# Query and key splits in a fused attention kernel: the first two bf16 parts cast by ScalarE, the rest subtracted straight from PSUM

## The diff under test

The copy of the fp32 product into QR goes. ScalarE casts the first part straight from PSUM at the slot of the product, VectorE subtracts it from PSUM one slot later and writes the rest to QR, ScalarE casts the second part from QR another slot later, and GpSimd makes only the last subtraction. The pad mask (half 2, rows 64 to 127) is read from PSUM as well, ahead of the subtraction. MISC is given back by the subtraction (`q_rest`) in place of the copy (`q_out`), and the wait for the reuse of QR (`q3`) moves from ScalarE to VectorE.

```diff
@@ -525,17 +525,11 @@
                             if slot == at + OUT_LAG + 3:
                                 half, c = PROJ_HALF[idx // 2], idx % 2
                                 lo, hi = halves(SEQ)[c]
-                                if half < 2:
-                                    src, mid, low = QR[:, lo:hi], Q2[:, half, lo:hi], Q3[:, half, lo:hi]
-                                else:
-                                    src, mid, low = QR[0:E, lo:hi], K2B[:, lo:hi], K3[:, lo:hi]
-                                pool.wait_ge(S("q_rest"), 6 * b + idx + 1)
+                                src, mid, low = ((QR[:, lo:hi], Q2[:, half, lo:hi], Q3[:, half, lo:hi]) if half < 2 else
+                                                 (QR[0:E, lo:hi], K2B[:, lo:hi], K3[:, lo:hi]))
+                                pool.wait_ge(S("q2"), 6 * b + idx + 1)
                                 apart(pool)
-                                pool.tensor_scalar(mid, src, 1.0, 0.0, ALU.mult, ALU.add).then_inc(S("q2"), 1)
-                                pool.wait_ge(S("q2"), 6 * b + idx + 1)
                                 pool.tensor_tensor(low, src, mid, ALU.subtract).then_inc(S("q3"), 1)
-                                if half == 2:
-                                    pool.wait_ge(S("q3"), 6 * b + idx + 1)
                     if D1:
                         b = it - 1
                         if slot == DEN_AT + 1:
@@ -706,26 +700,22 @@
                             act.wait_ge(S("resid_psum"), b + 1)
                             act.copy(R[:, b, :, :], PS[:, MISC, 0:TILES * D].rearrange("p (t d) -> p t d", t=TILES)).then_inc(S("resid"), 1)
                         for idx, at in enumerate(PROJ_AT):
+                            half, c = PROJ_HALF[idx // 2], idx % 2
+                            lo, hi = halves(SEQ)[c]
+                            top, mid, src = ((Q1[:, half, lo:hi], Q2[:, half, lo:hi], QR[:, lo:hi]) if half < 2 else
+                                             (K1[:, lo:hi], K2B[:, lo:hi], QR[0:E, lo:hi]))
                             if slot == at + OUT_LAG:
-                                half, c = PROJ_HALF[idx // 2], idx % 2
-                                lo, hi = halves(SEQ)[c]
-                                act.wait_ge(S("proj"), 6 * b + idx + 1)
-                                at_least(act, "q3", 6 * b + idx - 1)
-                                if half == 0:
-                                    act.wait_ge(S("pads"), 2 * b + c + 1)
-                                act.copy(QR[:, lo:hi], PS[:, MISC, 0:hi - lo]).then_inc(S("q_out"), 1)
-                            if slot == at + OUT_LAG + 1:
-                                half, c = PROJ_HALF[idx // 2], idx % 2
-                                lo, hi = halves(SEQ)[c]
 
                                 if c == 0 and half < 2:
                                     at_least(act, f"q_in{half}", 16 * PARTS * b)
                                 if c == 0 and half == 2:
                                     at_least(act, "k_in0", 16 * PARTS * b)
                                     at_least(act, "k_in1", 16 * PARTS * b)
-                                dst, src = (Q1[:, half, lo:hi], QR[:, lo:hi]) if half < 2 else (K1[:, lo:hi], QR[0:E, lo:hi])
-                                act.wait_ge(S("q_out"), 6 * b + idx + 1)
-                                act.copy(dst, src).then_inc(S("q1"), 1)
+                                act.wait_ge(S("proj"), 6 * b + idx + 1)
+                                act.copy(top, PS[0:P if half < 2 else E, MISC, 0:hi - lo]).then_inc(S("q1"), 1)
+                            if slot == at + OUT_LAG + 2:
+                                act.wait_ge(S("q_rest"), 6 * b + idx + 1)
+                                act.copy(mid, src).then_inc(S("q2"), 1)
                     if M:
                         for c, at in enumerate(V_AT):
                             if slot == at + OUT_LAG:
@@ -1010,18 +1000,17 @@
                             stage(dve.tensor_tensor(AN[:, :, :], AC[:, :, :], s1(3), ALU.mult), "a_norm")
 
                         for idx, at in enumerate(PROJ_AT):
-                            if slot == at + OUT_LAG + 2:
+                            if slot == at + OUT_LAG + 1:
                                 half, c = PROJ_HALF[idx // 2], idx % 2
                                 lo, hi = halves(SEQ)[c]
                                 r = P if half < 2 else E
                                 top = Q1[:, half, lo:hi] if half < 2 else K1[:, lo:hi]
                                 dve.wait_ge(S("q1"), 6 * b + idx + 1)
-                                stage(dve.tensor_tensor(QR[0:r, lo:hi], QR[0:r, lo:hi], top, ALU.subtract), "q_rest")
-                        for c, at in enumerate(PROJ_AT[:2]):
-                            if slot == at + OUT_LAG + 3:
-                                lo, hi = halves(SEQ)[c]
-                                at_least(dve, "pads_in", 16 * EXPERTS * b)
-                                stage(dve.tensor_scalar(MK[E:2 * E, lo:hi], QR[E:2 * E, lo:hi], 0.0, None, ALU.not_equal), "pads")
+                                at_least(dve, "q3", 6 * b + idx - 1)
+                                if half == 2:
+                                    at_least(dve, "pads_in", 16 * EXPERTS * b)
+                                    stage(dve.tensor_scalar(MK[E:2 * E, lo:hi], PS[E:2 * E, MISC, 0:hi - lo], 0.0, None, ALU.not_equal), "pads")
+                                stage(dve.tensor_tensor(QR[0:r, lo:hi], PS[0:r, MISC, 0:hi - lo], top, ALU.subtract), "q_rest")
                     if D1:
                         b = it - 1
                         k24 = HEADS * TILES
@@ -1362,7 +1351,7 @@
                             if slot == at:
                                 half, c = PROJ_HALF[idx // 2], idx % 2
                                 lo, hi = halves(SEQ)[c]
-                                side_bank("q_out", 6 * b + idx + 1)
+                                side_bank("q_rest", 6 * b + idx + 1)
                                 if idx == 0:
                                     pe.wait_ge(S("xft"), 2 * b + 2)
                                     pe.wait_ge(S("cleared"), 4)
```

## The computation

```python
h = tok(x)                                   # patches @ W + b        -> (16, 196, 64)
h = concatenate([h, txt], axis=1)            # -> (16, 708, 64)
h = h + attn(layernorm(h))                   # first stage, not touched here
y = layernorm(h)
# four heads of 16, four experts per head
sx  = einsum('bsh,ndh->bnsd', y, hl_w) + hl_b
pad = sx == 0
q   = einsum('bnsd,neod->bneso', sx, wq)
k   = einsum('bnsd,nod->bnso', sx, wk)
v   = einsum('bnsd,nod->bnso', sx, wv)
scores = einsum('bnesd,bntd->bnest', q, k) * 4 + causal
qkv = where(pad, 0, einsum('bnest,bntd->bnesd', softmax(scores), v))
# gate over the experts, residual, layer norm, two small layers, layer norm, gate over the heads
return h + ffn(...)
```

## Baseline

| | before |
|---|---|
| time, median of 3 | 1688.28 us (1685.89 to 1688.89) |
| profiled execution | 1688.36 us, span 1686.6 us |
| TensorE busy (matmul) | 1439.7 us, 85% |
| VectorE busy | 1310.8 us, 78% |
| ScalarE busy | 932.2 us, 55% |
| GpSimd busy | 716.4 us, 42% |
| chain that ended last | TensorE 49%, VectorE 31%, ScalarE 7%, issue 5%, GpSimd 5% |

### Profiler output for the unedited kernel

One profiled execution on the slowest core, in us unless ns is written; L12 is line 12 of the kernel. 1 busy time (PEld: TensorE's weight loads), 2 busy tenths in 40 slices (PEclk: granted clock), 3 DMA queues, 4 the chain that ended last, 5 costly groups with the idle time before them and its releaser, 6 DMA issues.

```text
span 1686.6 us, 33054 instructions
## 1 busy us (share of the span) xinstructions
PE 1439.7 (85%) x12474; PEld 823.1 (49%) x12474; DVE 1310.8 (78%) x2680; ACT 932.2 (55%) x2023; POOL 716.4 (42%) x837
## 2 busy tenths in 40 slices
PE   3898378998989898989898989898989899989862
PEld 2777234454545454545454545454545454545331
DVE  1676488788888888888888898989898989887432
ACT  1433115766656565656566656666666666565740
POOL 1322532345444444444445454545454535442432
PEclk7899579999999999999999999999999999999985
DMA  8000235222323232323232222222222322230000
GB/s 316 1 1 1 30 49 62 34 39 34 43 35 43 34 43 34 43 34 43 35 42 34 37 32 38 33 37 34 36 32 36 41 35 43 35 43 2 7 5 4
DMA packets 59638, 65.83 MB, mean 39 GB/s; under 512 B 20312, under 2 KB 58200, under 8 KB 58456
## 3 DMA queue, kind: packets, MB, share of 16 engines
q1 hardware_dynamic: 55792, 60.25, 24.7%
q10 hardware_dynamic: 3688, 3.48, 0.7%
HBM read 13.31 MB, written 2.90 MB: 10 GB/s over the span
## 4 chain that ended last, share of the span: by engine, by line
PE 49%; DVE 31%; ACT 7%; issue 5%; POOL 5%; ACTq 2%; DMA 0%; SPq 0%; POOLq 0%; DVEq 0%
PE PS L1287 12%; DVE NM L913 11%; PE PS L1249 9%; PE PS L1264 8%; PE PS L1299 4%; POOL S L564 4%; ACT PT L667 4%; PE PS L1317 2%; DVE NP L913 2%; PE PS L1394 2%; PE PS L1267 2%; DVE OT L942 2%; DVE Y L1060 2%; PE PS L1399 1%; DVE YC L963 1%
## 5 line engine op out<-in xcount | busy, mean ns | idle before, releaser
L667 ACT ACTIVATE PT<-PS 128x392 f32<-128x392 f32 (+3 forms) x1408 | 690.1, 522 | 283.1 <-PE PS L1249 277.7
L913 DVE TENSOR_REDUCE NM<-PS 128x1 f32<-128x452 f32 (+4 forms) x1216 | 689.5, 586 | 162.1 <-PE PS L1264 105.7
L1264 PE MATMUL PS<-KA,QA 125*128 125x452 bf16 (+5 forms) x2048 | 490.7, 292 | 58.1 <-DVE NM L913 27.9
L1249 PE MATMUL PS<-QA,KA 128*128 128x392 bf16 (+3 forms) x1408 | 484.2, 346 | 64.6 <-ACT PT L667 57.6
L502 POOL TENSOR_SCALAR_AFFINE_SELECT PT<-PT 128x512 f32<-128x512 f32 (+1 forms) x384 | 249.0, 658 | 373.9 <-ACT PT L667 372.4
L1287 PE MATMUL PS<-PT,VA 128*32 128x196 f32 (+4 forms) x5120 | 306.0, 366 | 0.4 <-POOL PT L502 0.4
L1264 PEld LDWEIGHTS PS<-KA,QA 125*128 125x128 bf16 (+1 forms) x2048 | 181.5, 100 | 203.4 <-DVE NM L913 93.2
L1249 PEld LDWEIGHTS PS<-QA,KA 128*128 128x128 bf16 (+1 forms) x1408 | 143.8, 103 | 251.0 <-ACT PT L667 163.2
L1267 PE MATMUL PS<-MASKB,IDB 128*128 128x128 bf16 (+3 forms) x896 | 226.6, 253 | 0.0
L1287 PEld LDWEIGHTS PS<-PT,VA 128*32 128x32 f32 x5120 | 137.6, 109 | 151.5 <-issue 124.6
L564 POOL TENSOR_TENSOR S<-S,NEG_HALF 128x24 f32<-128x24 f32 x32 | 137.0, 4282 | 2.7
(11 more groups left out here) (202 smaller groups left out, 1624.6 us busy)
## 6 DMA issues: line engine op xcount, KB each, us to landing
QA<-Q SPq DMA_DIRECT2D x192, 177.0 KB, 6.4
X<-in_x SPq DMA_DIRECT2D x8, 1176.0 KB, 17.1
KA<-K SPq DMA_DIRECT2D x128, 44.2 KB, 6.8
KA<-K2B SPq DMA_DIRECT2D x64, 44.2 KB, 7.0
MT<-MK SPq DMA_DIRECT2D x64, 44.2 KB, 4.4
out<-OUT SPq DMA_DIRECT2D x16, 160.0 KB
H<-in_txt ACTq DMA_DIRECT2D x8, 256.0 KB, 14.1
QA<-NT SPq DMA_DIRECT2D x32, 33.2 KB
```

The lines of the kernel that those rows point to most:

```text
L667: act.activation(PT[j][0:r, e0:e0 + ne, lo - j * P:lo - j * P + w], PS[0:r, ring_bank(S_BANKS, p, slot), 0:ne * w].rearrange("p (e w) -> p ...
L913: dve.tensor_reduce(dst, PS[0:r, ring_bank(M_BANKS, 1 - p, slot), 0:ne * w].rearrange("p (e w) -> p e w", e=ne), AX.X, ALU.max, negate=Tru ...
L1249: pe.matmul(PS[0:r, ring_bank(S_BANKS, p, slot), 0:ne * w], KA[p][:, n, j * P:j * P + r], QA[p][:, h0:h0 + ne, lo:lo + w], start=True, sto ...
L1264: mm = pe.matmul(bank[:, e * w:(e + 1) * w], QA[q][0:P - MROWS, n * EXPERTS + e0 + e, s0:s0 + r], KA[q][0:P - MROWS, n, lo:lo + w], start= ...
```

## Timing with the edit

Run time went up by 1.5%.

The kernel got slower: 1715.25 us (median, 1711.12 to 1716.81) against 1688.59 us (1685.89 to 1691.73) measured beside it, a ratio of 1.0153 with a 95% interval of 1.0128 to 1.0179, or 26.7 us. The predicted 1686 us and its range up to 1697 us missed it.

A forecast was written before the change was run, and what follows sets the result against it. TensorE and VectorE were taken to share the main loop's limit. With moved work about zero, 1688.3 - 3 (less GpSimd overlap) - 1 (earlier subtraction) + 2 (tighter coupling) gave about 1686 us, range 1677 to 1697 us.

The forecast's parts named there:

- The work moved: Main loop: ScalarE near even, VectorE's 96 subtractions still 514 ns, GpSimd about 47 us less; about zero on the path.
- The subtraction one slot earlier: At the one place read, the subtraction would fall into VectorE's 0.91 us gap; perhaps 1 us gained at best.
- Less GpSimd work trims VectorE: Where GpSimd overlaps, VectorE's subtraction took 743 ns instead of 514; trimming perhaps 96 times 30 ns gains 3 us.
- MISC held longer and the second cast behind VectorE: MISC held until VectorE has subtracted, ScalarE's second cast waiting for VectorE: tighter coupling of the engines, charged 2 us.
- The way to the slower side: Slots 39/42 and 73/76: TensorE stands 0.5 us, VectorE runs dry; 16 us, about 1701 us; slower by over 0.2%: chance 0.27.

## Afterwards

### Why the prediction was wrong

The main cause of the 26.7 us lies on VectorE in slots 71 to 79 of every step, where the last query half, the second layer norm and the transposes of the output meet. VectorE's layer-norm multiplication is slowed by GpSimd, and the subtraction behind it ends as late as before the change (4.08 us after the start of the multiplication, 4.06 before). But before, only GpSimd waited for it. Now TensorE and ScalarE do: TensorE for MISC, the one bank that all side products share, and ScalarE with its second cast. Four edits there, all at the fifth and sixth product, took the time from 1715.3 to 1691.3 us, against 1687.2 us for the kernel before. Giving MISC back by a copy on ScalarE and making the second cast later brought it to 1704.9 us; with the fifth product's second cast back on GpSimd it was 1696.3 us; with VectorE's subtraction also back behind the next maxima 1691.3 us. So the two waits behind the subtraction (with the clock that they cost, three falls of 1.2 us in the full steps) are worth some 10 us, the slowed multiplication some 9, the place of the subtraction in VectorE's order some 5. These prices hold in this order: GpSimd's cast put back first and alone brought 3 us, not 9, as the two waits were still there.

- **The work moved.** Forecast as nearly even on ScalarE, the same 514 ns for the subtraction on VectorE, and 47 us less on GpSimd. Right in kind and near in size: ScalarE 934.2 us for 932.2, the subtraction of a query half 512 ns. GpSimd lost 70 us, not 47, since its casts had taken 55.0 us in all and its other operations got shorter too.
- **The subtraction one slot earlier, +1 us of gain.** It was read at slots 39 to 42, and there the subtraction did fall into VectorE's gap, which shrank from 0.91 to 0.48 us. But the step gained nothing by it: it was 0.4 us ahead at slot 34, before that place, and 0.3 us ahead at slot 53, behind it. What gave the lead, at the halves of the keys, was not tested. At slot 73's product the earlier slot was a loss: the subtraction went ahead of the maxima of slot 75, for whose bank TensorE waits ahead of slot 78. Moving it back alone, with the other causes already gone, took the time from 1696.3 to 1691.3 us.
- **Less GpSimd work trims VectorE, 3 us of gain.** The subtractions did get shorter by what was forecast, 3.1 us in all (49.5 for 52.5), but VectorE as a whole did not: this step had the wrong sign. When GpSimd has made the factor of the layer norm, which VectorE waits for, it now starts its own subtraction 0.07 us ahead of VectorE's multiplication by that factor, which then takes 1.20 us instead of 0.56. The multiplications of the layer norm took 8.4 us more in all (33.1 for 24.7). Before, VectorE started 0.05 us ahead of GpSimd's cast, and GpSimd was the one to wait (0.86 us for a cast of 0.49).
- **MISC held longer and the second cast behind VectorE, charged 2 us.** This is the term that failed: it was right in kind and mis-sized, at 2 us for some 10. It was read where the next user of the bank is far off in time; at slot 76 it isn't. Before, the copy had ended 1.5 us ahead of the transposes of the output (767.82 for 769.35 us); after, the subtraction ends at 781.43 us and the transposes start at 781.58, behind a wait of 1.10 us. ScalarE's second cast waits for the same subtraction, 2.37 us, and holds up the exponentials of slot 76. The two waits lie side by side: from 1715.3 us, the copy that frees MISC early measured 1709.5 us alone, the later cast alone 1713.7 us, both together at the last product 1704.9 us.
- **The way to the slower side, about 1701 us.** It named TensorE standing still for the bank in two pairs of slots and VectorE running dry, at 0.5 us each. It was right in kind for the pair 73 and 76, where TensorE waited 1.10 us, and absent at 39 and 42, where no product waited for the subtraction. It left out the late normalized output (ready 3.1 us after the start of the multiplication, 2.6 before), the second wait beside it and the clock: in three of twelve full steps after the change the granted clock fell to 0.5 during that standstill, and those steps took 89.5 us, not 88.3 to 88.6.

What stays open is the last 4 us (ratio 1.0026, interval 1.0016 to 1.0035) with all four edits in: the steps of that trace are no longer than before the change. What is seen is a main loop that starts 2.2 us later, which also varies from run to run (214.3 to 218.0 us), and a tail 1.0 us longer.

### What to carry to other kernels

When a buffer's release moves from one engine to another, look at every place where the buffer is used, not at one: read when each next user comes, and what stands ahead of the new release in the order of its engine. Where two engines wait for one late operation, taking the wait off one of them can bring little, as here, so an experiment that takes one away and finds little has not cleared it. In a kernel whose engines run close to in step, a saved operation also shifts what starts beside what; look for the pairs on VectorE and GpSimd that begin within 0.1 us of each other.

### What the runs showed of the hardware

**Where VectorE and GpSimd overlapped, the first to start kept its time and the other ended late.** Where GpSimd's subtraction (0.85 us) started 0.07 us ahead of VectorE's multiplication of two SBUF operands, the latter ended 0.42 us behind it (777.35 + 1.20 against 777.28 + 0.85). Where a mask of 0.64 us started 0.07 us ahead, it ended 0.41 us behind that (780.34 + 0.98 against 780.27 + 0.64). Where VectorE started 0.05 us ahead, it took its 0.56 us and GpSimd's cast grew from 0.49 to 0.86. The lateness is the same 0.41 to 0.42 us behind GpSimd's end whether GpSimd's operation is 0.85 or 0.64 us long, which fits waiting for its end and not a shared rate; but it is less than the multiplication's own 0.56 us, so a part of the loser's operation does pass beside the other. The Trainium skill, "SBUF — State Buffer", section "SBUF: two separate sides", calls the port pair of the two "an exclusive lock, not a bandwidth split" that goes to the first to start, also for a VectorE operation with two SBUF inputs against a GpSimd operation that reads SBUF; these three pairs agree on who wins.

**In the full steps TensorE's clock fell only where it had stood still, and not each time.** In step 6 after the change TensorE waits 0.60, 0.46 and 1.10 us in short order (slots 75 to 76), as in the other steps, and in three of twelve steps the granted clock fell in the last of these waits from 1.00 to about 0.5, that is from 2.4 to 1.2 GHz; the three transposes, as seen in the run with the later cast, took 0.82 us instead of 0.49, and the step some 1.2 us more (89.5 for 88.3). With the copy back at the last product the waits of 0.61 and 0.46 us stay and the third is 0.98 us long and comes later, at slot 78; there it never fell in these steps. With the second cast later it fell in six of twelve, which hid a gain of 0.1 to 0.4 us in the other steps. With GpSimd's cast alone back one wait of 1.23 us was left, and it fell in six of twelve too. In the kernel before and in the three variants with both waits taken away it never fell in these steps. The Trainium skill, "TensorE: Matmul & The Clock Gate", section "The HAM clock gate", says that the clock is set "based on how busy the PE has been recently"; the trace agrees in that each fall came with this standstill, though in nine of twelve steps the same standstill brought none.
